# Output biases added by GpSimd, normalisation and first query and key parts written by ScalarE, in a chain of five attention layers

**Trace summary.** The page is one execution under the profiler, slowest core; times in us unless marked ns, Lnnn a source line. Parts: engine busy times, 40 slices in busy tenths (PEclk is TensorE's granted clock), DMA queues, the critical chain, the costliest instruction groups (busy, mean ns, idle before and its releaser), DMA issues.

```text
span 318.6 us, 9133 instructions
## 1 busy us (share of the span) xinstructions
PE 279.7 (88%) x3268; PEld 173.6 (54%) x3268; DVE 228.2 (72%) x473; ACT 216.4 (68%) x462; POOL 185.7 (58%) x349
## 2 busy tenths in 40 slices
PE   2576688999979999988998999899999989999996
PEld 1462344465554666665676686657564546435535
DVE  4898859978872682776472687694979898888733
ACT  1023158668866768667788758898968786788972
POOL 3717414454764668787586759662879787851100
PEclk9977579999995999999999999999999999999999
DMA  4548911421382203333213212220123121220002
GB/s 132 149 110 254 289 24 35 110 59 37 92 245 67 72 26 80 99 84 83 71 45 84 52 52 54 52 69 10 44 61 77 37 67 44 72 74 23 3 3 66
DMA packets 40644, 24.75 MB, mean 78 GB/s; under 512 B 4880, under 2 KB 39576, under 8 KB 40344
## 3 DMA queue, kind: packets, MB, share of 16 engines
q1 hardware_dynamic: 37144, 17.71, 22.0%
q10 hardware_dynamic: 3072, 5.41, 5.2%
q0 software_dynamic: 384, 1.05, 1.1%
HBM read 7.56 MB, written 0.54 MB: 25 GB/s over the span
## 4 chain that ended last, share of the span: by engine, by line
PE 48%; DVE 12%; SPq 10%; DMA 10%; POOL 7%; issue 6%; ACT 5%; ACTq 1%; POOLq 0%; DVEq 0%
PE ps L705 9%; SPq L483 9%; PE ps L663 8%; PE ps L662 8%; PE ps L633 6%; DVE neg_max L978 5%; DMA q_stack<-max_rows_split 4%; PE ps L731 3%; PE ps L698 3%; PE ps L789 3%; DMA q_stack<-q_parts 2%; PE ps L800 2%; DVE k_stack L946 2%; PE ps L819 2%; ACT probs L844 2%
## 5 line engine op out<-in xcount | busy, mean ns | idle before, releaser
L978 DVE TENSOR_REDUCE neg_max<-ps 128x2 f32<-128x512 f32 (+1 forms) x256 | 160.0, 682 | 36.3 <-PE ps L662 35.8
L844 ACT ACTIVATE probs<-ps 128x512 f32<-128x512 f32 x256 | 134.4, 605 | 29.2 <-PE ps L663 26.8
L662 PE MATMUL ps<-k_stack,q_stack 62*128 62x256 bf16 (+1 forms) x640 | 62.9, 259 | 9.8 <-DMA q_stack<-q_parts 5.9
L663 PE MATMUL ps<-q_stack,k_stack 64*128 64x256 bf16 (+1 forms) x640 | 58.8, 254 | 10.2 <-DMA q_stack<-max_rows_split 5.9
L705 PE MATMUL ps<-probs,v_cols 128*32 128x256 f32 x768 | 55.3, 394 | 0.3 <-ACT probs L844 0.2
L662 PEld LDWEIGHTS ps<-k_stack,q_stack 62*128 62x128 bf16 x640 | 28.9, 96 | 39.6 <-issue 10.3
L663 PEld LDWEIGHTS ps<-q_stack,k_stack 64*128 64x128 bf16 x640 | 29.4, 95 | 32.6 <-DMA q_stack<-max_rows_split 8.8
L705 PEld LDWEIGHTS ps<-probs,v_cols 128*32 128x32 f32 x768 | 20.4, 110 | 17.6 <-issue 8.8
L507 POOL CAST max_parts<-neg_max 128x16 bf16<-128x16 f32 (+2 forms) x34 | 6.8, 200 | 39.2 <-DVE neg_max L978 38.7
L876 ACT ACTIVATE q_f<-ps,vec 128x256 f32<-128x256 f32 x32 | 15.0, 476 | 8.2 <-PE ps L731 8.0
L894 ACT ACTIVATE heads_raw<-ps 128x512 f32<-128x512 f32 x20 | 12.0, 600 | 12.6 <-PE ps L705 7.8
(11 more groups left out here) (123 smaller groups left out, 451.5 us busy)
## 6 DMA issues: line engine op xcount, KB each, us to landing
k_stack<-k_parts SPq DMA_DIRECT2D x120, 64.0 KB, 2.1
q_stack<-q_parts SPq DMA_DIRECT2D x114, 64.0 KB, 2.1
gates<-gates_dram ACTq DMA_DIRECT2D x1, 1536.0 KB, 7.1
w<-in_w ACTq DMA_DIRECT2D x1, 1024.0 KB, 9.7
rows<-in_rows ACTq DMA_DIRECT2D x1, 704.0 KB, 6.0
q_stack<-max_rows_split SPq DMA_DIRECT2D x44, 4.0 KB
w<-in_w ACTq DMA_DIRECT2D x1, 576.0 KB, 7.1
ctx_t<-in_ctx_t SPq DMA_DIRECT2D x4, 128.0 KB, 2.9
```

What stands on the lines that cost most here:

```text
L662: return nc.tensor.matmul(out, queries, keys, start=True, stop=True)
L663: return nc.tensor.matmul(out, keys, queries, start=True, stop=True)
L844: nc.scalar.activation(probs[:, n % PROB_BUFS, :], ps[bank_of["score", p, b, i]][:, :], ACT.Exp, scale=SCALE).then_inc(of(st), 1)
L978: nc.vector.tensor_reduce(dst, src, AX.X, ALU.max, negate=True).then_inc(of(st), 1)
```

**Old kernel.**

| what | before |
|---|---|
| median of 3 runs | 316.98 us (316.63 to 322.85) |
| profiled execution | 320.48 us, span 318.6 us |
| mean granted TensorE clock | 0.957 |
| PE busy | 279.7 us (88%) |
| DVE busy | 228.2 us (72%) |
| ACT busy | 216.4 us (68%) |
| POOL busy | 185.7 us (58%) |
| chain that ended last | PE 48%, DVE 12%, SPq 10%, DMA 10%, POOL 7%, issue 6%, ACT 5% |

**Computes.**

```python
q = rope(x @ Wq.T + bq); k = rope(ctx @ Wk.T)           # phase 0
x = softmax(q k^T * scale) v @ Wo.T + bo + x
x = x + g1 * (mha(mod(ln(x))) @ Wo1 + bo1)               # phase 1, two halves of the tokens
x = x + g2 * (cross(mod(ln(x0)), mod(ln(x1))) @ Wo2 + bo2)   # phase 2
x = x + g3 * (gelu(mod(ln(x)) @ fc1 + b1) @ fc2 + b2)
x = ln(attention(x, ctx) @ Wo3 + bo3 + x) * gamma + beta  # phase 3
x = x + attention(ln(x), ctx; weights rounded to -1, 0, 1) @ Wo4 + bo4   # phase 4
```

**Modification.** The bias matmuls ahead of the output projection and of fc2 are gone. GpSimd instead forms `base` = x + bias (in phases 1 and 2 and for the MLP, bias times gate, folded once for each batch), and VectorE adds `base` where it added x. ScalarE applies the norm as scale and bias from rstd and a new `shift` = -mean * rstd, which GpSimd makes. ScalarE also writes the first part of q and k from the PSUM bank, in phases 1 to 4. GpSimd presets the stacks, in float32 words. The weights come in six loads, the gate spread in four, and `ORDER`, `BANK_OF` and `COUPLED` are new throughout.

```diff
+TWO_ONES = 1.0 + 0x3F80 / 2.0 ** 23
-APPLY_ON = ("pool", "pool", "pool", "pool")
+PART_ON = ("act", "act", "act", "act", "act")
+APPLY_ON = ("act", "act", "act", "act")
+LOADS = ("x", "rows", 2, 1, 3, 4, 5)
+SPREADS = B
+W_GROUP = (0, 1, 3, 5, 5)
...
-W_GROUPS = (("v0", "o0"), ("q1", "fc2d"), ("ada0", "ada8"), ("q3", "o4"))
+W_GROUPS = (("v0", "o0"), ("q1", "o1"), ("ada0", "ada8"), ("q2", "o2"), ("fc1a", "fc2d"), ("q3", "o4"))
...
+        def preset_stacks(ops, b):
+            ops.memset(q_stack[:, b, :, :].rearrange("p e t -> p (e t)").bitcast(F32), 0.0)
+            return ops.memset(k_stack[:, b, :, :].rearrange("p e t -> p (e t)").bitcast(F32), TWO_ONES)
...
+                        g = gates[:, 2 * b:2 * b + 2, p, :]
+                        nc.gpsimd.tensor_tensor(g, g, row2(f"bo{p + 1}"), ALU.mult).then_inc(of(st), 1)
+                    else:
+                        nc.gpsimd.tensor_tensor(gate_bias[:, 2 * b:2 * b + 2, :], gates[:, 2 * b:2 * b + 2, 2, :],
+                                                row2("bfc2"), ALU.mult).then_inc(of(st), 1)
...
+                    add = gates[:, 2 * b:2 * b + 2, p - 1, :] if p in (1, 2) else row2({0: "bo0", 3: "bo3", 4: "bo4"}[p])
+                    nc.gpsimd.tensor_tensor(base[:, b, :, :], x[:, b, :, :], add, ALU.add).then_inc(of(st), 1)
...
+                elif kind == "base_mlp":
+                    pool.wait_ge(*done("add_out", p, b, 0))
+                    pool.wait_ge(*done("gate_fold", 2, b, 0))
+                    nc.gpsimd.tensor_tensor(base[:, b, :, :], x[:, b, :, :], gate_bias[:, 2 * b:2 * b + 2, :], ALU.add
+                                            ).then_inc(of(st), 1)
...
+                elif kind == "deviation":
+                    pool.wait_ge(*done("stats", p, b, int(p == 3)))
+                    nc.gpsimd.tensor_scalar(minus_mean[:, b, :], mean_var[:, b, :, 0], -1.0, None, ALU.mult)
+                    link(inverse_deviation(p, b, int(p == 3)))
+                    nc.gpsimd.tensor_tensor(shift[:, b, :], minus_mean[:, b, :], rstd[:, b, :], ALU.mult).then_inc(of(st), 1)
...
-                    for qt in range(NT):
-                        nc.tensor.matmul(out[:, qt * D:(qt + 1) * D], *bias_rows(b, qt, p), start=(qt == 0), stop=False,
-                                         skip_group_check=True)
                     pe.wait_ge(*done("take_heads_t", p, b, 0))
...
-                        nc.tensor.matmul(out[:, qt * D:(qt + 1) * D], ident[:, 0:1].broadcast_to([P, P]),
-                                         rows[:, R_AT["bfc2"], :], start=True, stop=False)
...
+                        last = nc.scalar.activation(f, src, ACT.Identity, bias=V(f"b{letter}{p}"))
+                        if PART_ON[p] == "act":
+                            if letter == "k":
+                                act.wait_ge(k_placed[b], 16 * len(SLOTS) * p)
+                            last = nc.scalar.activation(part, src, ACT.Identity, bias=V(f"b{letter}{p}"))
+                        last.then_inc(of(st), 1)
...
+                elif kind == "apply":
+                    act.wait_ge(*done("deviation", p, b, 1))
+                    src = (heads_t_gated if p == 1 else x)[:, b, :, :]
+                    for qt in range(NT):
+                        last = nc.scalar.activation(heads_normed[:, b, qt, :], src[:, qt, :], ACT.Identity,
+                                                    bias=shift[:, b, qt:qt + 1], scale=rstd[:, b, qt:qt + 1])
+                    last.then_inc(of(st), 1)
...
-                                            x[:, b, :, :], ALU.add).then_inc(of(st), 1)
+                                            base[:, b, :, :], ALU.add).then_inc(of(st), 1)
```

More of the change, by code:

```diff
@@ L92, in streams @@
         "D": ("dve", [(f"rope_add_{k}", 0, 0) for k in "kq" if f"{k}{b}" in ADD_ON_DVE]),
-        "Y": ("dve", only([("preset", 0, 0)], not first)),
+        "Y": ("pool", only([("preset", 0, 0)], not first)),
         "n": ("dve", [("normalise", p, 0) for p in phases]),
@@ L96, in streams @@
         "x": ("dve", [("stats", p, i) for p in phases[:-1] for i in range(1 + (p == 3))]),
-        "p": ("dve", [("apply", p, 1) for p in phases[:-1] if APPLY_ON[p] == "dve"]),
+        "p": ("pool", [("deviation", p, 1) for p in phases[:-1] if APPLY_ON[p] == "act"]),
         "f": ("dve", [("add_mlp", 2, 0)]),
@@ L114, in streams @@
         "j": ("pool", [("split_q", p, i) for p in phases for i in range(2) if p or f"q{b}" not in SPLIT_ON_DVE]),
-        "6": ("pool", [("part_k", p, 0) for p in phases[1:]]),
-        "7": ("pool", [("part_q", p, 0) for p in phases[1:]]),
+        "6": ("pool", [("part_k", p, 0) for p in phases if PART_ON[p] == "pool"]),
+        "7": ("pool", [("part_q", p, 0) for p in phases if PART_ON[p] == "pool"]),
         "d": ("pool", [(f"rope_add_{k}", 0, 0) for k in "kq" if f"{k}{b}" not in ADD_ON_DVE]),
@@ L122, in streams @@
         "L": ("pool", [("apply", 3, 0)]),
-        "Z": ("pool", [("gate_fold", i, 0) for i in range(2)]),
+        "b": ("pool", [("base", p, 0) for p in phases]),
+        "B": ("pool", [("base_mlp", 2, 0)]),
+        "Z": ("pool", [("gate_fold", i, 0) for i in range(3)]),
         "H": ("pool", only([("quantise", i, 0) for i in range(4)], first)),
@@ L127, in streams @@
         "3": ("sp", [("stack_max", p, g) for p, g in groups]),
-        "4": ("act", only([("spread", 0, 0), ("spread", 0, 1)], first)),
-        "9": ("act", only([("load", 0, i) for i in range(5)], first)),
+        "4": ("act", only([("keep_gates", 0, 0)] + [("spread", 0, i) for i in range(SPREADS)], first)),
+        "9": ("act", only([("load", 0, i) for i in range(len(LOADS))], first)),
         "5": ("sp", [("store", PHASES - 1, 0)]),
@@ new lines @@
+    "Y2M0m0Q3M0m09090w021j1j121M011m0M0m021M0m0M0m0M0M0m0d2k2s0M0M0T0C0M0M030m0d2q2j2m0m0m0m0K3M0m0j2s090R32222z3r3M1"
+    "m1w2d3M1S0e0Y3T0m1C0S0M1m1S0S0e0e0S0e0e0M1m1M1M1m1m1S0S0e0S0M1m130b1V0V0S0e0M1M1S0e0S0S0r312i2i21212m1s1e0e0e0m1"
+    "e0V0V0M1S0e0S0d3M1M122m1m1m1T1C131e0V0S0S0b0M1M1M1M1e0e0k3q39023V0V0V0m1M2h0S1m1m1m1S1S1M2m2s1m2e1e1U0n0i3T1C1M2"
+    "M2M2S1m2m2e1e1m2U0t0S1e1S1S1S131U0V1V1e1S1S1e1e1o0e1e1x0M2S1S1m2M2V1V1e1e1M2m2m2M2m2S1S1S113M2m213G0g0j3i323j3S1"
+    "23e1e1e1M2m2s2T2V1C2M2m2M2m232M2m2M2m2V1e113V1V190p0v0N0h1G0g0S2M2m2s2u0e2U1n140W0w0Q0q0j0j0M3M3T2m3U1C232t120S2"
@@ new lines @@
+    "S2e2M3m3M3m3e2S2U1e2S2e2K0k0i0m3S2S2S2M3M3o1x1p1V2V2e2e2e22020S2S2M3M3e2e2m3m340S2e2S2S2e2M3m3m3s3M3M310V2V2v1e2"
+    "T3C3M3M3m3m3m310M3m3i0m3m3M3m3N1M3u13310b2S2e2S2e2S2e2m3s3K1J3k140i1V2V2V2V211h2T3C3i1S3e3S3e3Q1q1U2W3w333M0M0M0"
+    "n2U211t221m0m0m0S3j1S3S3e3U2o2x2S3S3M0M0m0m0e3e3S321S3j1V3V3e3e311S3e3e3e321p2v2S3e3M0m0M0m0b3S3e3M0m0s0S3V3Z0V3"
+    "N2S3u2T0C0S330e3Q2q2j222K2S3V3e3M122m1M1M1M1e3e3Z1V3V3k24012i2V3h3M1M1M1M1m1m1m1m1S0e0U3n3S0m1m1b1m1i2j2S0W1w1U3"
+    "S0S0t3U3e012e0e0e0S0W2e0S0e0S0e0o3x3V0V0V0s1T1C1V0V0p3v3V0b01222M2m2M2m2M2M231N3V0V0m2m2Z2Z2M2m2u3h0w2K3k313U0n0"
@@ new lines @@
+    "Q3S1S1i3i3M2M2m2m2q313M2e1U0t0S1S1e1m2s2e1S1e1e1U0o0Z2T213C232S1e1V1S1e1S1e1V1V1V1V1V1x0V1p0v0V1N0h1u0S2e2S2e2j3"
+    "23j3b2U1n1Q0q0j0S2S2U1t1S2S2e2e2e2e2S2S2U1o1j0K0e2e22323x1p1M3M3m3k0M3m3m3v1V2V2V2V2V2V2V2V2M3m3h2M3M3m3m3N12020"
+    "20M3u1M3i0i010U2n2K1k1i11010Q1m3m3U21111t2U2o2s3q1j1x2p2W3M0m0M0m0T3C333W040M0M0M0m0m0i1j1M0m0m0M0M0w3v2W1w1N2u2"
+    "S3e3S3e3K2k2S3m0m0s0T0C0i2V3S3Q2S3V3e3S3e3Z3S3q2S3Z3Z0e32121V3e3e3e3Z0V32111w0M1m130M1m1M1m1V3S0S0M1M1V3M1m1m122"
+    "S0S0e0e0e0e0V3V3h31212m1S0e0M1m1M1m1S0e0S0e0S0e0j222U3n3V0V0V0j222s1V0V0T1C131i212b3V0V0V0h0Z1U3U0n0t3U39090U0t0"
@@ new lines @@
+    "b0S1e1S1e1S1e1S1e1o3x3U0o0M2m2p3S1v3S1S1e1e1e1M2M2S1e1m2V1V1V1V1N3u3x0p0v0m2M2M2m2b1M2m2m2M2m2M2V1V1V1V1h1K3N0m2"
+    "W2k313u0Q3q3s2U1a0T2C232K0i3i323w2k0j3j3F0i0n1U1t1l0U1o1x113B0p1F0l0K3W3w3i0S2S213S2e2e2S2S22323v1e2e2F0f0F0A0a0"
+    "l0101010k3Z3N1u1V2Q0q0j0j0V2M3M3V2e2Z1S2M3M3S2e2e2m3m3m3m3S2e2F1l1M3m3M3m3M3M3m3m3V2V2V2B1V2V2h2F1K2k22020b220U2"
+    "s3T3C3K1n2U2M0b3m0M0H0M0M0m0m0m0l133F1f1k1i1i1S3t2S3e3U2F1l1S312o2e3e3S3e3x2M0M0M0p2Q1V3q1M0j1m0j1M0m0m0m0s0S3S3"
+    "B2V3V3V3M0M0m011W0m0S3S3e3e3b1V3V3v2N211e3e3M0M0m0m0m0M0M0m0u2V3T0C0w0V3h311F2l2M0m0m0s0U3n3F2212121M1M1b0l2U3T0"
@@ new lines @@
+    "C030M1t3S0e0m1S0e0M1m1m1F2i2i2S0S0S0S0m1e0e0e0U3f2F2S0o3x3B3l2e0M1M1M130e0S0p3Q2q212m1e0M122v3M112m1m1V0V0m1M1m1"
+    "m1S0M1S0S0e0e0S0e0e0b2V0V0s1T1C1N3u3j222M1M1m1m1m1S0S0j2S0S0e0e0V0V022e0e0F3l3F3M1m1M1m1V0V0h031H0H0S1l3e1M1m1S1"
+    "M2i3i3M2s1W1w1m2m2U0n0F3f3e1U0t0T1C1M2m2H0S1e1S1e13113U013F3l3S1e1S1M2M2M2o0x0L0S1e1e1Q3q3V1V1m2m2S1e1M2M2M2S1M2"
+    "e1m2m2S1S1S1V1V1m2m2m2S1S1e1e1e1e1e1S1e1S1e1M2M2m2m2j3V1V1K0k0x0M2s2M2M2M2T2C2j3V1V1h113p0v0m2m2232323W3W2m2m232"
+    "U1n110i0s210w2N0M3u0w3M3M3T2C2U1t1i0Q0q0j0m3m3m3M3j0m3S2S2S2e2e2e2U1o1M3m332S2S2S2S2e2e2e2S2x1M3m3M3m3M3m3L1V2V2"
@@ new lines @@
+    "S2S2e220e2e2e2s3M3m3S2M3M3e2m3S2e2V2V2M3m3m3x1S2S2e2M3M320m3S2m3e2e2S2e220V2V210T3C333K1p1M3b3M3k1i1M0M0M0m3m3v1"
```

(120 more changed lines are left out.)

104 lines of the change are left out of this document (18 added, 86 removed).

**Effect.** The changed kernel takes 302.46 us (median of 4 runs, 301.08 to 303.54) against 319.15 us for the kernel before in the same comparison: a ratio of 0.95, 95% interval 0.9388 to 0.9612. From here on medians and ranges leave out the runs that lie over 1.5% above the fastest of their kernel; with them, as the texts written beforehand count, the changed kernel stands at 302.57 us, and with the bias matmuls, the presets, and the parts and norms put back at 310.26, 308.42 and 315.55 us. Measured once more beside the experiments the changed kernel took 301.87 us (300.4 to 303.27) against 321.86 us (319.18 to 323.2), ratio 0.9385 (0.9307 to 0.9464).

The account below looks back on a forecast made before the run. The prediction took TensorE to bound the kernel: 316.98 us less 13.5 for bias matmuls, less 3 for load waits, plus 5 for late exponentials on ScalarE gave 305.5, about 306 us, 8 times in 10 between 298 and 317 us.

Parts of the forecast that it names:

- TensorE as the bound: TensorE busy 279.7 of 318.6 us, about half the chain of waits, its idle time mostly in the first 40 us.
- Bias matmuls: 16.8 us of busy time, 80% counted, 13.5 us: Matmuls ahead of projections (8.1 + 5.5 us) and fc2 (3.2 us) leave TensorE; some overlapped waiting, so 13.5 us gain.
- ScalarE: 28 us more work, priced as 5 us of loss: First parts (15 us) and norm halves (13 us) join ScalarE's 216 us; late exponentials cost 5 us.
- about where it was: GpSimd loses casts and norms, gains bases, folds and presets; its total hardly changes, with no time priced.
- The late stretch that was feared for: At 280 to 300 us ScalarE was already busy 17.9 of 20 us; exponentials there would be late, 5 us.
- The forecast's route to the slow side: ScalarE becomes the bound, its 28 us all delaying exponentials: about 328 us; slower by over 2% given 0.11.
- Presets: named, not priced: VectorE loses its stack presets, which GpSimd gains; no time was given for it.
- Loads: two waits for maxima shorten by 1.5 us each: Smaller, partly later loads and a four-piece gate spread shorten waits of 4.83 and 5.11 us, 3 us in all.

**Why the prediction was right in sum and wrong in its terms.**

**Main cause.** The gain of 20 us in the second comparison (321.86 to 301.87 us) is made by three removals in an order laid for them: first parts and norms from GpSimd to ScalarE, the bias matmuls from TensorE, the presets from VectorE. With the new order and the old engines the kernel took 329.4 us, 7.6 us more than the kernel before beside it. From there the changed kernel is 27.5 us away, and putting back single parts of it cost 13.7 us (first parts and norms on GpSimd again, 315.55 us), 5.7 us (the bias matmuls, 307.6 us) and 4.8 us (the presets on VectorE, 306.63 us): 24.2 us together. The other 3 us are no more than the spread of one kernel's runs (300.4 to 303.27 us); the loads, the gate spread and GpSimd's base work, which also differ, were not taken alone. The largest of the three is ScalarE's work. In the kernel before, with its old order, the same move made the time 20 us longer (342.24 us). That it needs the new order is argued from this and not shown: GpSimd has no base work in that kernel, so the move may pay only where it has, and no run has the move in the new order without the base work.

**The total.** The forecast was 306 us with 298 to 317; it is 302.46. That the sum fitted is in part luck, as the errors of its terms cancelled: the bias matmuls were priced some 7 us too high, the presets' 5 us were left out, and the move to ScalarE stood as a loss of 5 us where undoing it cost 13.7.

**TensorE as the bound.** It was the busiest engine, at 88% before and 89% after. But of its 38.9 us of idle time before, only 17.3 lie in the first 40 us (it is busy for 22.68 of them), less than half, where the prediction saw most of it. The larger part lay later, and there the gain of ScalarE's work lies too: with parts and norms back on GpSimd TensorE was idle for 14.1 us more, hardly any of it in the first 40 us, and its busy time stayed the same (267.8 us against 268.2).

**Bias matmuls: 16.8 us of busy time, 80% counted, 13.5 us.** This step failed in its size. With them alone put back the changed kernel took 5.7 us more; with them alone taken away the old kernel took 6.9 us less. The failing assumption was that busy time of a group comes off the engine's total: taking the groups away lowered TensorE's busy time by 7.2 us (279.7 to 272.5) in the old kernel, and putting them back raised it by 6.9 us (268.2 to 275.1) in the new. Groups overlap their neighbours: in the kernel before the busy times of all groups of matmuls add up to 337.2 us, in an engine that is busy for 279.7. The Trainium skill, page "Perfetto Trace Analysis", section "Identifying the Most-Contended Engine", says that matmul busy share is not a good measure of how close a kernel is to its roofline, because matmuls are pipelined. The runs here agree that it misleads: at 88% busy, 16.8 us of matmul rows gave 6.9 us of time.

**ScalarE: 28 us more work, priced as 5 us of loss.** The size of the work was right (29.5 us measured), the sign of its effect was wrong. The prediction priced the load on the receiver and gave nothing for taking the steps from GpSimd. GpSimd's total was 186 us before and 187.5 us after, "about where it was", as the prediction said; but with parts and norms on it again, beside its base work, the kernel took 13.7 us more, though GpSimd was busy for only 217.9 of 312.3 us. It then held 16% of the chain of waits, and 2 to 3% without them. This share shows the norms in the path, but it is no price: with the norms alone back it was 14% and the kernel took 2.5 us more, with the parts alone back 2% and 8.0 us more. By what path the parts cost their share stays open. The late stretch that was feared for did not suffer: from 200 to 280 us ScalarE was busy for 74.9 of 80 us and TensorE for 78.9. The forecast's route to the slow side (about 328 us if all of ScalarE's work delayed the exponentials) has a real relative: the kernel before with ScalarE's work alone went from 321.86 to 342.24 us, but there TensorE waited 11.0 us for the norms, and the exponentials' idle time was no longer than before (25.0 us against 29.2).

**Presets: named, not priced.** The prediction said that VectorE loses them, and put that at nothing without a reason. This step failed. They stood ahead of the first rope work: it began at 16.30 us before and at 12.42 us after, and with them back on VectorE the kernel took 4.8 us more and read its first heads 5.1 us later. VectorE was busy for 72% on the mean, but in the first 17 us it was what the first scores waited for: the chain of the kernel before holds 6.9 us of these memsets there.

**Loads: two waits for maxima shorten by 1.5 us each.** The waits of 4.83 and 5.11 us are not found again; three of 2.70, 3.20 and 4.07 us stand in their stead, and three short ones of 1.8 to 2.0 us are gone from the chain, which holds 10.0 us of such waits after (12.3 in a second profile) and 15.5 us before. The long ones begin where a load or a piece of the gate spread was just issued (73.14, 123.98 and 144.72 us), so the contention seems to have moved with them. No run took the loads alone, so no run shows the 3 us of this term.

**The order.** The prediction gave it no time. With the old engines it costs 7.6 us, with the new ones the three removals account for most of the rest; how good another order for the new engines could be was not tried. As each undoing ran in an order laid for the change, the single costs are those of this order.

**What to carry to other kernels.**

Price a change of engine by the path, not by the load: an engine at 70% in its own order can hold the time, and one at 78% can carry the steps, if they are placed for it. Treat a moved step and the place it is moved to as one change: the same move to ScalarE was worth 13.7 us in the changed kernel and its order, and cost 20 us in the kernel before and its order. Do not take a share of the chain for a price, nor matmuls' busy time for time to be had; a run that undoes the step alone tells it.

**What the runs showed of the hardware.**

A norm half of 128 elements took 798 ns on GpSimd and 498 ns on ScalarE with scale and bias read for each partition. The Trainium skill, page "ScalarE: Activation LUTs", section "What ACT_TABLE_LOAD costs", gives 280 ns with a bias read for each partition, 0.833 ns for each element, and some 93 ns more for each further operand of this kind; an estimate from it is 480 ns (280 + 93 + 0.833 x 128), and the trace agrees within 4%. By contrast a cast of 256 elements was no slower on GpSimd (396 ns) than the same part written by ScalarE from PSUM (479 to 483 ns), and moving these parts gained all the same: with them alone back on GpSimd the kernel took 8.0 us more. How much of that is the hand-over saved between the two engines was not measured by itself. GpSimd's two groups in the kernel before:

```profile
L518 POOL TENSOR_SCALAR heads_normed<-x,mean_var,rstd 128x128 f32<-128x128 f32 x24 | 18.9, 798 | 1.3
...
L597 POOL CAST q_parts<-q_f 128x256 bf16<-128x256 f32 x16 | 6.3, 396 | 12.8 <-ACT q_f L876 12.8
```

Around the new waits for maxima the clock fell as well. In the changed kernel, by stretches of 10 us (columns as above):

```profile
120.00:130.00 10.00, 6.61 (x68) 4.49 (x66) 7.72 (x17) 5.39 (x16) 6.15 (x14) 0.98 0.43 120
130.00:140.00 10.00, 10.00 (x117) 6.15 (x116) 3.14 (x6) 6.91 (x17) 7.54 (x11) 0.50 0.32 81
```

TensorE was busy for 6.61 of 10 us around the wait of 3.20 us at 125.70 us, and in the next 10 us the granted clock was 0.50, the level of 1.2 GHz, with the engine busy throughout. The lead in the readings of heads shrank there: the seventh starts 13.2 us earlier than before the change (117.99 against 131.15), the eighth 6.3 us (140.87 against 147.22). The kernel before had a like dip after its wait of 5.11 us at 89.05 us:

```profile
90.00:100.00 10.00, 8.13 (x90) 4.11 (x92) 5.33 (x12) 6.24 (x15) 4.43 (x10) 0.78 0.55 159
100.00:110.00 10.00, 9.29 (x132) 5.96 (x127) 6.53 (x13) 7.08 (x16) 6.61 (x12) 0.87 0.32 82
```

So the dip moved rather than appeared, and the mean granted clock is nearly the same, 0.957 before and 0.952 after.
